# Attention with exact row maxima: the weighted sum issued in halves, one row maximum in two taken in halves, and small copies moved between engines

**Trace summary.** How to read it: one execution, slowest core, us unless ns; L and a number is a source line. 1 busy time by engine, 2 the same in 40 slices (tenths; PEclk the granted TensorE clock), 3 DMA queues, 4 the chain that set the end, 5 groups by cost and what they waited for, 6 DMA issues and landing times.

```text
span 1027.3 us, 19887 instructions
## 1 busy us (share of the span) xinstructions
PE 984.4 (96%) x5895; PEld 528.1 (51%) x5895; DVE 817.9 (80%) x1023; ACT 677.7 (66%) x1273; POOL 216.4 (21%) x166
## 2 busy tenths in 40 slices
PE   8999999999999999999999999999999999999995
PEld 6877533333333333333333333333342688888884
DVE  4368899999999999999999999999942466666665
ACT  3332677777777777777777777777776445545542
POOL 4754400000000000000000000000001456666643
PEclk9999999999999999999999999999996899999999
DMA  7894213403133032230331304313202222222001
GB/s 268 235 315 172 84 30 51 69 21 53 40 55 52 22 53 48 43 55 22 52 56 38 52 22 67 52 27 61 76 7 67 70 65 83 82 82 75 28 21 42
DMA packets 47730, 72.16 MB, mean 70 GB/s; under 512 B 9808, under 2 KB 21712, under 8 KB 47696
## 3 DMA queue, kind: packets, MB, share of 16 engines
q1 hardware_dynamic: 43184, 67.15, 28.0%
q10 hardware_dynamic: 4512, 4.59, 1.3%
HBM read 45.49 MB, written 25.69 MB: 69 GB/s over the span
## 4 chain that ended last, share of the span: by engine, by line
PE 74%; ACT 13%; DVE 5%; issue 4%; DMA 2%; POOL 1%; SPq 0%; DVEq 0%; POOLq 0%; ACTq 0%
PE ps L613 25%; PE ps L527 24%; ACT probs L824 12%; PE ps L711 8%; PE ps L751 5%; PE ps L553 4%; PE ps L635 2%; PE ps L482 2%; PE ps L560 2%; DMA q_parts<-parts 1%; DVE mx L991 1%; PE ps L643 1%; DVE fused L1168 1%; PE ps L491 1%; DVE x L1127 1%
## 5 line engine op out<-in xcount | busy, mean ns | idle before, releaser
L991 DVE TENSOR_REDUCE mx<-ps 128x1 f32<-128x1024 f32 x512 | 602.3, 1217 | 43.0 <-PE ps L482 42.9
L824 ACT ACTIVATE probs<-ps 128x512 f32<-128x512 f32 x1024 | 529.2, 603 | 155.8 <-PE ps L527 155.8
L482 PE MATMUL ps<-k_stack,q_stack 48*128 48x512 f32 x1024 | 396.4, 467 | 2.2 <-DVE mx L991 2.1
L527 PE MATMUL ps<-q_stack,k_stack 50*128 50x512 f32 x1024 | 377.8, 450 | 19.9 <-ACT probs L824 3.5
L527 PEld LDWEIGHTS ps<-q_stack,k_stack 50*128 50x128 f32 x1024 | 168.9, 185 | 308.7 <-ACT probs L824 278.1
L613 PE MATMUL ps<-probs,v_ones 128*32 128x512 f32 x2048 | 277.1, 613 | 0.7 <-ACT probs L824 0.7
L482 PEld LDWEIGHTS ps<-k_stack,q_stack 48*128 48x128 f32 x1024 | 164.9, 184 | 31.5 <-DVE mx L991 14.1
L1264 POOL COPY v_ones<-v_all 128x512 f32 (+1 forms) x16 | 9.8, 614 | 572.1 <-PE ps L613 572.1
L1168 DVE SCALAR_TENSOR_TENSOR fused<-ps,su_sb,silu 128x512 f32<-128x512 f32 x64 | 47.3, 747 | 69.6 <-ACT silu L901 52.1
L1353 POOL TENSOR_TENSOR f_lo<-fused,f_hi 128x512 fp32r<-128x512 f32 x64 | 84.4, 1320 | 61.8 <-ACT f_hi L906 60.8
L906 ACT ACTIVATE f_hi<-fused 128x512 fp32r<-128x512 f32 x64 | 40.4, 631 | 67.1 <-DVE fused L1168 67.1
(11 more groups left out here) (96 smaller groups left out, 797.7 us busy)
## 6 DMA issues: line engine op xcount, KB each, us to landing
k_stack<-k_parts SPq DMA_DIRECT2D x96, 128.0 KB, 4.5
q_stack<-q_parts SPq DMA_DIRECT2D x192, 64.0 KB, 4.7
q_parts<-parts SPq DMA_DIRECT2D x16, 512.0 KB, 3.6
k_parts<-parts SPq DMA_DIRECT2D x16, 512.0 KB, 3.1
x_raw<-x_cols SPq DMA_DIRECT2D x8, 512.0 KB, 5.7
y_raw<-o_sb SPq DMA_DIRECT2D x128, 32.0 KB
y_in<-y_raw SPq DMA_DIRECT2D x16, 256.0 KB
r_in<-row_rinv SPq DMA_DIRECT2D x16, 256.0 KB
```

The source lines that it names most:

```text
L482: ins = nc.tensor.matmul(mscore[r % 2][:, half * NB:(half + 1) * NB], q_stack[p][at, qc, h, qt * P:(qt + 1) * P], k_stack[p][at, h, half * ...
L527: nc.tensor.matmul(score_bank(n), k_stack[p][at, h, kt * P:(kt + 1) * P], q_stack[p][at, qc, h, :], start=True, stop=True).then_inc(score_ ...
L824: nc.scalar.activation(probs[:, rt % 2, h, :], score_bank(G * rt + h), ACT.Exp, scale=SCALE)\
L991: nc.vector.tensor_reduce(out=mx[:, (r // MPC) % 2, at:at + 1], in_=mscore[r % 2], axis=AX.X, op=ALU.max).then_inc(mscore_free[r % 2], 1)
```

**Old kernel.**

| | before |
|---|---|
| time, median of 3 (lowest to highest) | 1019.89 us (1019.18 to 1035.2) |
| the profiled execution: time, span | 1029.12 us, 1027.3 us |
| busy: TensorE, VectorE, ScalarE, GpSimd | 984.4, 817.9, 677.7, 216.4 us |
| chain that ended last: TensorE, ScalarE, VectorE | 74%, 13%, 5% |
| its largest lines: weighted sum L613, scores L527, exponentials L824 | 25%, 24%, 12% |

**Computes.**

```python
# x: (4, 1024, 256) float32; 16 heads of 16; rotary on q and k
att = softmax(einsum('bhqd,bhkd->bhqk', q, k) / 4)       # rows of 1024 keys
x = layernorm(x + einsum('bhqk,bhkd->bhqd', att, v) @ wo.T)
x = layernorm(x + ffn(x))                                # silu(x@wg*sg)*(x@wu*su) @ wd * sd, int8 weights
```

**Change tried.**

- TensorE: `times_v` works on half of the queries at a time, the first half after the second pair, the other after the third; the maxima matmuls are shifted by one half row against the scores; the order of the heads in a step is 0, 1, 2, 3; the eight bodies of phase 2 are written out, on GpSimd too, where a hardware loop ran seven.
- VectorE: of the two row maxima of a step the odd one is taken as two reductions of 512 columns, each with its own semaphore count; a small maximum (`join_max`) joins the halves once in a chunk.
- ScalarE copies `pv` out (`copy_o`), which VectorE did.
- GpSimd splits the maxima in two parts, not negated; the k stacks hold rows of minus one.

```diff
-    SCORE_HEAD = (2, 0, 1, 3)
+    SCORE_HEAD = (0, 1, 2, 3)
@@ max_scores
-                if half == 0:
-                    pe.wait_ge(mscore_free[r % 2], MPG * i + r // 2)
+                if r % 2 == 0 and half == 0:
+                    pe.wait_ge(mscore_free[0], MPG * i + r // 2)
+                if r % 2 == 1 and r > 1:
+                    pe.wait_ge(mscore_free[1], 2 * MPG * i + 2 * (r // 2) + half - 1)
...
-                if half == 1:
+                if r % 2 == 1:
+                    ins.then_inc(mhalf_full, 1)
+                elif half == 1:
                     ins.then_inc(mscore_full, 1)
@@ TensorE, phase 2
-            def times_v(t, rt):
+            def times_v(t, rt, part):
 
                 p, kt = (rt // (QC * KT)) % 2, rt % KT
-                pe.wait_ge(exp_done, G * (t + 1))
+                cols = slice(part * CH // 2, (part + 1) * CH // 2)
+                if part == 0:
+                    pe.wait_ge(exp_done, G * (t + 1))
                 for n, h in enumerate(SCORE_HEAD):
-                    ins = nc.tensor.matmul(pv[2 * HD * h:2 * HD * (h + 1), :], v_ones[p][:, kt, h, :],
-                                           probs[:, rt % 2, n, :], start=(kt == 0), stop=(kt == KT - 1),
+                    ins = nc.tensor.matmul(pv[2 * HD * h:2 * HD * (h + 1), cols], v_ones[p][:, kt, h, :],
+                                           probs[:, rt % 2, n, cols], start=(kt == 0 and part == 0), stop=(kt == KT - 1),
                                            skip_group_check=True)
-                ins.then_inc(pv_done, 1)
+                if part == 1:
+                    ins.then_inc(pv_done, 1)
...
                         if not (last and n >= G * STEPS):
                             scores(i, n, last)
-                        if ahead:
-                            max_scores(i, r + m // 2, m % 2)
+
+                        r, half = divmod(2 * (2 * j + LEAD) + 1 + m, 2)
...
+                        max_scores(i, r, half)
...
-                    times_v(t, j)
+                    times_v(t, j, 0)
...
                     beside(2)
+                    times_v(t, j, 1)
                     beside(3)
...
-            with pe.Fori(0, BODIES - 1) as i:
-                phase2(i, False)
-            phase2(BODIES - 1, True)
+            for i in range(BODIES):
+                phase2(i, i == BODIES - 1)
@@ ScalarE, phase 2
+            def copy_o(i, k):
+                act.wait_ge(pv_done, START + KT * (4 * i + k + 1))
+                act.wait_ge(o_stored[k % 2], START + O_STORE * (2 * i + k // 2))
+                nc.scalar.activation(o_sb[:, k % 2, :], pv, ACT.Copy).then_inc(pv_free, 1)
...
                         exps(t + 1, j + 1)
+                        if j % KT == KT - 1:
+                            copy_o(i, j // KT)
@@ VectorE
             def row_max(i, r):
 
-                dve.wait_ge(mscore_full, 2 * MPG * i + r + 1)
                 at = MAX_HEAD[r % G] * TPC + (r % MPC) // G
-                nc.vector.tensor_reduce(out=mx[:, (r // MPC) % 2, at:at + 1], in_=mscore[r % 2],
-                                        axis=AX.X, op=ALU.max).then_inc(mscore_free[r % 2], 1)
+                if r % 2 == 0:
+                    dve.wait_ge(mscore_full, MPG * i + r // 2 + 1)
+                    nc.vector.tensor_reduce(out=mx[:, (r // MPC) % 2, at:at + 1], in_=mscore[0],
+                                            axis=AX.X, op=ALU.max).then_inc(mscore_free[0], 1)
+                else:
+                    for half in range(2):
+                        dve.wait_ge(mhalf_full, 2 * (MPG * i + r // 2) + half + 1)
+                        nc.vector.tensor_reduce(out=mx_half[:, (r // MPC) % 2, at, half:half + 1],
+                                                in_=mscore[1][:, half * NB:(half + 1) * NB],
+                                                axis=AX.X, op=ALU.max).then_inc(mscore_free[1], 1)
+
+            def join_max(c, rc):
+                for k in range(2):
+                    dve.wait_ge(mscore_free[k], (k + 1) * MPC // 2 * (c + 1))
+                nc.vector.tensor_tensor(mx[:, rc % 2, 0:MPC // 2], mx_half[:, rc % 2, :, 0], mx_half[:, rc % 2, :, 1],
+                                        ALU.max).then_inc(mx_joined, 1)
...
-                        if j % KT == KT - 1 and r % 2 == 0 and not (last and j == STEPS - 1):
-                            copy_o(i, j // KT)
-
-                        if j % KT == 3 and more and r % 2 == 0:
-                            split_max_first(4 * i + c, c)
-                            split_max(4 * i + c, c)
+                        if j % KT == 2 and more and r % 2 == 1:
+                            join_max(4 * i + c, c)
@@ GpSimd
-            nc.gpsimd.memset(k_stack[1][:, :, :].bitcast(fp32), 1.0).then_inc(k_ones[1], 1)
+            nc.gpsimd.memset(k_stack[1][:, :, :].bitcast(fp32), -1.0).then_inc(k_ones[1], 1)
...
+            def split_max(c, rc):
+                pool.wait_ge(mx_joined, c + 1)
+                pool.wait_ge(mx_transposed, c)
+                nc.gpsimd.tensor_copy(mx_part[0], mx_halves(rc)).then_inc(mx_step, 1)
+                pool.wait_ge(mx_step, c + 1)
+                nc.gpsimd.tensor_tensor(mx_part[1], mx_halves(rc), mx_part[0].bitcast(fp32), ALU.subtract)\
+                  .then_inc(mx_split, 1)
```

More of the change, by code:

```diff
@@ L117, in build_attention_ffn_block @@
         mx = sb("mx", [P, 2, MPC], fp32)
+        mx_half = sb("mx_half", [P, 2, MPC // 2, 2], fp32)
         mx_parts = sb("mx_parts", [P, P], fp32r)
@@ L184, in build_attention_ffn_block, with mx_halves @@
                    for k in range(PARTS)]
+        def mx_halves(rc):
+            return mx[:, rc % 2, :].rearrange("p (half m) -> p half m", half=HALVES)
         down_ps = ps[:, 0:2 * NB]
@@ L216, in build_attention_ffn_block @@
         v_ready = sem("v_ready")
-        mscore_full = sem("mscore_full")
+        mscore_full, mhalf_full, mx_joined = sem("mscore_full"), sem("mhalf_full"), sem("mx_joined")
         mscore_free = [sem(f"mscore_free{k}") for k in range(2)]
@@ L605, in _ @@
             chunk(7, 1, range(8), 20, (2, 4))
-            def times_v(t, rt):
+            def times_v(t, rt, part):
                 p, kt = (rt // (QC * KT)) % 2, rt % KT
-                pe.wait_ge(exp_done, G * (t + 1))
+                cols = slice(part * CH // 2, (part + 1) * CH // 2)
+                if part == 0:
+                    pe.wait_ge(exp_done, G * (t + 1))
                 for n, h in enumerate(SCORE_HEAD):
-                    ins = nc.tensor.matmul(pv[2 * HD * h:2 * HD * (h + 1), :], v_ones[p][:, kt, h, :],
-                                           probs[:, rt % 2, n, :], start=(kt == 0), stop=(kt == KT - 1),
+                    ins = nc.tensor.matmul(pv[2 * HD * h:2 * HD * (h + 1), cols], v_ones[p][:, kt, h, :],
+                                           probs[:, rt % 2, n, cols], start=(kt == 0 and part == 0), stop=(kt == KT - 1),
                                            skip_group_check=True)
-                ins.then_inc(pv_done, 1)
+                if part == 1:
+                    ins.then_inc(pv_done, 1)
             first_scores(0)
+            max_scores(0, FIRST_MAX, 0)
             first_scores(1)
-            max_scores(0, FIRST_MAX, 0)
+            max_scores(0, FIRST_MAX, 1)
             first_scores(2)
-            max_scores(0, FIRST_MAX, 1)
             first_scores(3)
@@ L626, in _ @@
             max_scores(0, FIRST_MAX + 1, 1)
+            max_scores(0, FIRST_MAX + 2, 0)
             pe.wait_ge(proj_read[7], START + CHUNKS)
@@ L652, in phase2 @@
                         pe.wait_ge(k_ones[1], 1)
[L653 to L659, removed]
                     def beside(m):
@@ L665, in beside @@
                             scores(i, n, last)
-                        if ahead:
-                            max_scores(i, r + m // 2, m % 2)
+                        r, half = divmod(2 * (2 * j + LEAD) + 1 + m, 2)
+                        if last and r >= 2 * MPG:
+                            return
+                        if r % MPC == 0 and half == 0:
+                            p, qc = (r // MPG) % 2, (r // MPC) % QC
+                            if qc == 0:
+                                pe.wait_ge(k_loaded[p], STACK_LOAD * (i + 1 + (r // MPG) // 2))
+                            pe.wait_ge(q_loaded[p][qc], STACK_LOAD * (i + 1 + (r // MPG) // 2))
+                        max_scores(i, r, half)
                     beside(0)
@@ L686, in phase2 @@
                         for k in range(2):
-                            pe.wait_ge(mscore_free[k], GROUPS * MPG // 2)
+                            pe.wait_ge(mscore_free[k], (k + 1) * GROUPS * MPG // 2)
                         pe.wait_ge(wo_split, 2)
@@ L969, in _ @@
         def _(dve):
-            nc.vector.memset(k_stack[0][:, :, :].bitcast(fp32), 1.0).then_inc(k_ones[0], 1)
+            nc.vector.memset(k_stack[0][:, :, :].bitcast(fp32), -1.0).then_inc(k_ones[0], 1)
```

(28 more changed lines are left out.)

**After the run.** The kernel now needs 3.5% less time.

The changed kernel takes 982.75 us (median of 4, 980.78 to 988.97) against 1019.53 us before: a ratio of 0.965, with an interval of 0.9622 to 0.9678. That is 36.8 us less, and faster by more than 2%.

A forecast was written before the change was run, and what follows sets the result against it. A TensorE-ScalarE loop of 2.6 us bounds phase 2; halving the sum leaves TensorE and VectorE floors, 2.50 us a step instead of 2.64. 0.13 times about 240 steps saves 31 us: 989 us, range 972 to 1014.

The forecast's parts named there:

- The loop: Phase 2, TensorE and ScalarE: score matmul, exponential, next score matmul, whole weighted sum set the 2.6 us step; halved, 2.1 to 2.2.
- The new floors: Phase 2 step after the change: TensorE's issue 2.3 to 2.45 us, VectorE's work 2.4 to 2.45, 2.50 expected with some waiting.
- the rival with 0.8 for a half: Half a weighted sum costs 0.8 us, not 0.55; TensorE needs 2.8 a step, about 1060 us; slower given 0.10.
- The total: Whole kernel: 0.13 us saved in each of about 240 phase 2 steps, or 31 us, giving 989 us.
- cost of 2 us for the halved maxima in phase 1: Phase 1: the halved reductions were said to cost about 2 us.
- the written-out bodies bring nothing: Phase 2 loop ends: no gain, since 84 us stretches across loop ends show the same busy times as those within.
- a cost of 0.1 us: VectorE in phase 2: a reduction taken in halves pays its fixed part again, an estimated 0.1 us.
- VectorE's copies: Phase 2: VectorE reaches 2.4 to 2.45 us a step once each chunk's 0.68 copy and the split are gone; ScalarE absorbs the copy.
- relief of VectorE brings the gain: Follow-up theory, no chance given: the gain is work taken off VectorE; with the sum whole, time stays 980 to 992 us.

**Why the time came out within the range, and which step was wrong.**

The main cause of the outcome: half of the weighted sum (the matmuls of the probabilities with v) left a loop between TensorE and ScalarE that had set a step of phase 2 at 2.60 us, and the step fell to TensorE's own issue, 2.47 us, at which no TensorE matmul waits any more. With the weighted sum issued whole again and all else of the change kept, the kernel took 1024.67 us against 982.75, and the step was 2.60 again. A pair below is a score matmul with half a maxima matmul, four in a step; a half body is 16 steps.

- **The loop.** The prediction put the step down to score matmul, exponential, next score matmul and the whole weighted sum, 2.6 us in all. That held: with the whole sum put back the same four terms read 0.53 + 0.65 + 0.43 + 0.99.
- **The new floors.** Forecast were 2.3 to 2.45 us for TensorE, 2.4 to 2.45 for VectorE, and 2.50 a step with the transposes. Measured were 2.47 for TensorE (four pairs 1.33, two halves of the sum 1.14), 2.42 of work for VectorE (0.05 of the 2.47 idle), and 39.96 / 16 = 2.50 with the transposes. TensorE's floor is thus 0.02 above the forecast. The half sum at 0.57 us lay in the forecast 0.5 to 0.6. Two halves cost 1.14 where the whole took 0.99, so the rival with 0.8 for a half did not come.
- **The total.** Forecast were 31 us and 989 us, measured 36.8 and 982.75. Thirteen of the sixteen half bodies gave 29.1 us, 2.24 each or 0.14 a step where 0.13 was said, which makes 33.6 us instead of 31 for the forecast's 240 steps. From the last of them to the end about 5 us were gained, 4.3 of them in phase 2 by the comparison with the whole sum put back. The forecast's cost of 2 us for the halved maxima in phase 1 did not show: the first copy of v there came at 90.32 us against 92.05 before, and with the odd maxima whole at 90.66, in a spread of 89.7 to 93.1.
- **The step that failed: "the written-out bodies bring nothing".** This was read from stretches of 84 us of the kernel before. A body takes 84.4, so each stretch holds about one loop end and none could serve for comparison; the timeline does show that this loop has no gap at its ends, but it says nothing of the changed one. With the halved sum the loop's body is half as long again in matmuls and weight loads, 1536 for 1024, and with the bodies looped the changed kernel took 1047.78 us. TensorE stood 32.5 us in all at six returns to the loop's start, 5.65 us at one of them, and ran at 1.2 GHz behind it. The body was fetched again on each trip: 41 instruction packets between 190 and 710 us, where the kernel before has none. Writing the bodies out may gain nothing in the kernel before, but without it the change is a loss of some 2% (0.9 to 3.2).
- **What the prediction did not see.** It treated the halved odd maxima as a cost of 0.1 us and had no loop through VectorE. With the odd maxima taken whole and the rest kept, the kernel took 1095.96 us, slower than before by 7%: half of the weighted sum stands between the two matmuls that fill a maxima buffer, and one reader for both closes a loop of 2.90 us. Two readers cut it. In the kernel before with only the sum halved and the bodies written out, the same loop made a step of 2.83 us and a time of 1075.27 us. That the forecast holds all the same is luck in part: it was made for a change that cuts this loop and has no loop ends, and it knew the price of neither.
- **VectorE's copies.** The forecast was right that VectorE needed them gone. With the copy of the weighted sum and the split of the maxima put back on it, the kernel took 1025.92 us: in each half body VectorE was busy 1.6 us more and idle 1.0 more, and all of the 2.6 was passed on. The larger part was the copy, 0.69 us behind a wait of 0.58 for the sum, twice in a half body.

So the rival, that relief of VectorE brings the gain, is both refuted and half true: with the sum whole it brings nothing (1024.67), and without it the halved sum brings nothing (1025.92). Each of the four parts, taken back alone, costs the whole gain or more. What stays open: the exact number of instructions at which a loop's body stops being held, how much of the 5.65 us at a loop's end is due to the stack loads that filled the DMA engines at that moment, and how copy and split share the cost of VectorE's copies, as they were moved together; nor were the order of the heads, the shift of the maxima by half a row and the rows of minus one taken back by themselves.

**What to carry to other kernels.**

When an interleaving on an in-order engine is changed to cut one loop, list the loops that the moved piece now falls into: here the half sum left the loop through ScalarE (2.60 us; the step is now 2.47 and that loop no longer sets it) and entered the one through VectorE (2.83 to 2.90), and it paid only once each half row had a reader of its own. Before an engine's instructions are split finer inside of a hardware loop, count the body and watch the instruction queue's packets; "no gap now" says nothing of a longer body. Parts of a change can be worth nothing one by one and 36.8 us together, so undo them one by one from the finished kernel as well as adding them to the old one.

**What the runs showed of the hardware that was not expected.**

- A loop on TensorE with 1024 matmuls and weight loads in its body ran seven trips with 18 instruction packets in the whole program, none of them between 190 and 710 us; with 1536 it was fetched on each trip, 76 packets, and TensorE stood 5.4 or 6.0 us at an end on average (32.5 and 36.2 us in six, in two kernels).
- Behind such a gap the granted clock was 0.50, the lower level of 1.2 GHz, in one case for less than 10 us and in another for at least 26 us, although TensorE's rows cover nearly all of it (20.00 of 20.00 us in the later part; their ends are modelled). The Trainium skill, "TensorE: Matmul & The Clock Gate", Part 1, has the clock fall when TensorE idles and rise with activity. The fall agrees (0.53 in the stretch with 0.68 of 5.00 us busy); the 20 us at 0.50 with matmuls throughout show that a TensorE that is busy by the profile can stay at the lower level.
- A maximum over 512 columns of PSUM takes 0.68 us by itself and 1.28 for two in a row, over 1024 columns 1.23, or 1.14 until the next one starts; two halves cost VectorE about 0.1 us more than the whole.
